# Relative attention: four banks for the rough scores, filler products, and scores ahead of rough scores in two rounds

### Which function is being tuned?

```python
q = (x @ wq).reshape(Bs, Ss, H, HD)
k = (x @ wk).reshape(Bs, Ss, H, HD)
v = (x @ wv).reshape(Bs, Ss, H, HD)
p = (pe @ wp).reshape(2 * Ss - 1, H, HD)
ac = jnp.einsum('bihd,bjhd->bhij', q, k)
bd_full = jnp.einsum('bihd,phd->bhip', q, p)
bd = bd_full[:, :, jnp.arange(Ss)[:, None], rel]
att = jax.nn.softmax((ac + bd) * scale, axis=-1)
attn_out = jnp.einsum('bhij,bjhd->bihd', att, v).reshape(Bs, Ss, Ds) @ wo
src = src + attn_out
```

### What was edited?

Only the first phase is touched. `first.x`, `v`, `y` and `scaled` move into columns of the buffer that later takes the keys, and a third buffer of exponentials is added. Rough scores of turn 0 use two more banks in odd steps. The last rounding rest of the all-head projections moves from VectorE to GpSimd. Filler products (results unused) are added: 8 while turn 0 is split, 1 behind each rough step of turn 0. In the first two rounds the scores stand ahead of the rough scores of turn 1. The wait ahead of a turn's maxima is counted by pair. Weighing values, adding to the residual and the output projection stand one round later.

```diff
-        self.x, self.v, self.y, self.scaled = (halves_of(ph.sb(f"first_{n}", [P, T])) for n in ("x", "v", "y", "scaled"))
+        self.x, self.v, self.y, self.scaled = (halves_of(c.keys[:, T * n:T * n + T]) for n in range(2, 6))
...
+SPLIT_WARM_PRODUCTS = 8
...
-        probs = [ph.sb(f"probs{p}", [P, HG, T]) for p in range(2)]
+        probs = [ph.sb(f"probs{p}", [P, HG, T]) for p in range(3)]
...
+        def rough_banks(u, k):
+            return score_ps if u == 0 and k % 2 else rough_ps
...
+                def low_of_all(n):
+                    pool.wait_ge(all_m, n + 1)
+                    nc.gpsimd.tensor_tensor(all_split[2][:, n], all_rest[:, n], all_split[1][:, n], ALU.subtract).then_inc(all_low, 1)
...
                 turn(0, 0)
                 turn(0, 1)
+                low_of_all(0)
+                low_of_all(1)
+                turn_low(0, 0)
+                turn_low(0, 1)
                 turn(0, 2)
                 turn(0, 3)
-                turn_low(0, 0)
-                turn_low(0, 1)
...
                     for rr in range(2):
-                        if n_rough(u, pair, k, rr) > 2:
-                            pe.wait_ge(maxed, n_rough(u, pair, k, rr) - 2)
-                        nc.tensor.matmul(rough_ps[rr], rot_hi[u % 3][:, 2 * pair + rr, q_tile], angle_hi[:], start=True, stop=False)
+                        before = 2 if u else 4
+                        if n_rough(u, pair, k, rr) > before:
+                            pe.wait_ge(maxed, n_rough(u, pair, k, rr) - before)
+                        nc.tensor.matmul(rough_banks(u, k)[rr], rot_hi[u % 3][:, 2 * pair + rr, q_tile], angle_hi[:], start=True, stop=False)
...
                     if t == 0:
-
-                        pe.wait_ge(halves, HG)
+                        pe.wait_ge(maxed, n_rough(0, 1, NT - 1, 1))
...
-                project_v(0)
+                pe.wait_ge(halves, 1)
+                keep_warm(SPLIT_WARM_PRODUCTS, score_ps[0])
                 turn(0, 2)
                 turn(0, 3)
+                project_v(0)
...
                 for k in range(NT):
                     rough_position(0, 0, k)
                     rough_content(0, 0, k)
+                    keep_warm(1, av_ps)
                 for k in range(NT):
...
+                    keep_warm(1, av_ps)
...
+                            if t == 0 and n < 2:
+                                scores_content(t, j, pair)
+                                scores_position(t, j, pair)
                             rough_position(t + 1, n // NT, n % NT)
                             rough_content(t + 1, n // NT, n % NT)
...
-                            scores_content(t, j, pair)
-                            scores_position(t, j, pair)
+                            if t or n >= 2:
+                                scores_content(t, j, pair)
+                                scores_position(t, j, pair)
...
-                        if n == 2:
-                            if t + 1 < TURNS:
-                                project_v(t + 1)
-                            if t:
-                                project_out(t - 1)
-                        if n == 3:
+                        if n == 2 and t + 1 < TURNS:
+                            project_v(t + 1)
+                        if n == 3 and t:
+                            project_out(t - 1)
+                        if n == 4:
                             weigh_v(t, 0)
-                        if n == 4:
-                            weigh_v(t, 1)
...
-                        if n == 6:
+                        if n == 5:
+                            weigh_v(t, 1)
+                        if n == 7:
                             weigh_v(t, 2)
...
-                    if 4 * t + j >= 2:
-                        act.wait_ge(weighed, 4 * t + j - 1)
+                    if 4 * t + j >= 3:
+                        act.wait_ge(weighed, 4 * t + j - 2)
...
+                narrow(0, 0)
+                narrow(0, 1)
                 middle_of_all(0)
                 middle_of_all(1)
...
-                    if u and pair == 0 and k == 0:
-                        dve.wait_ge(max_turned, 2 * u)
+                    if u and k == 0:
+                        dve.wait_ge(max_turned, 2 * (u - 1) + pair + 1)
...
-                all_less_middle(0)
-                all_less_middle(1)
...
-                        if n == 3 and t:
+                        if n == 4 and t:
                             add(t - 1)
```

More of the change, by code:

```diff
@@ L529, in rough_position @@
                         pe.wait_ge(rest_done, 4)
+                    if (u, pair, k) == (0, 0, 1):
+                        pe.wait_ge(halves, 3)
                     if k == 0:
@@ L544, in rough_content @@
                     for rr in range(2):
-                        nc.tensor.matmul(rough_ps[rr], qs[u][rows_of(rr), pair, q_tile], ks[u][rows_of(rr), pair],
+                        nc.tensor.matmul(rough_banks(u, k)[rr], qs[u][rows_of(rr), pair, q_tile], ks[u][rows_of(rr), pair],
                                          start=False, stop=True).then_inc(rough, 1)
@@ L604, in weigh_v @@
                     for r in range(HG):
-                        last = nc.tensor.matmul(av_ps[32 * r:32 * r + 32, :], vaug[t % 2][:, j, r], probs[j % 2][:, r],
+                        last = nc.tensor.matmul(av_ps[32 * r:32 * r + 32, :], vaug[t % 2][:, j, r], probs[(4 * t + j) % 3][:, r],
                                                 start=(j == 0), stop=(j == NT - 1))
@@ L617, in project_out, with keep_warm @@
                         nc.tensor.matmul(o_ps, wo[:, t], avn[:, cols], start=True, stop=True).then_inc(o_ready, 1)
-                def keep_warm(n):
+                def keep_warm(n, ps):
                     for _ in range(n):
-                        nc.tensor.matmul(misc_ps[:, 0:H], c.ones, first.x[0], start=True, stop=True)
-                keep_warm(FIRST_WARM_PRODUCTS)
+                        nc.tensor.matmul(ps[:, 0:H], c.ones, c.consts[:, 0:2].rearrange("p k n -> p (k n)"), start=True, stop=True)
+                keep_warm(FIRST_WARM_PRODUCTS, misc_ps)
                 pe.wait_ge(w_here, 16)
@@ L724, in exps @@
                 def exps(t, j, pair):
-                    if 4 * t + j >= 2:
-                        act.wait_ge(weighed, 4 * t + j - 1)
+                    if 4 * t + j >= 3:
+                        act.wait_ge(weighed, 4 * t + j - 2)
                     for rr in range(2):
                         act.wait_ge(scored, n_score(t, j, pair, rr))
-                        nc.scalar.activation(probs[j % 2][:, 2 * pair + rr], score_ps[rr], ACT.Exp, scale=SCALE).then_inc(exped, 1)
+                        nc.scalar.activation(probs[(4 * t + j) % 3][:, 2 * pair + rr], score_ps[rr], ACT.Exp, scale=SCALE).then_inc(exped, 1)
                 def copy_av(t):
@@ L753, in _ @@
                 copy_v(0)
-                for r in range(HG):
-                    narrow(0, r)
+                narrow(0, 2)
+                narrow(0, 3)
                 narrow(1, 0)
@@ L800, in all_less_high @@
                     nc.vector.tensor_tensor(all_rest[:, n], all_ps[n], all_split[0][:, n], ALU.subtract).then_inc(all_less_h, 1)
-                def all_less_middle(n):
-                    dve.wait_ge(all_m, n + 1)
-                    nc.vector.tensor_tensor(all_split[2][:, n], all_rest[:, n], all_split[1][:, n], ALU.subtract).then_inc(all_low, 1)
                 def turn(u, s):
@@ L816, in maxima @@
                 def maxima(u, pair, k):
-                    if u and pair == 0 and k == 0:
-                        dve.wait_ge(max_turned, 2 * u)
+                    if u and k == 0:
+                        dve.wait_ge(max_turned, 2 * (u - 1) + pair + 1)
                     for rr in range(2):
                         dve.wait_ge(rough, n_rough(u, pair, k, rr))
-                        nc.vector.tensor_reduce(max_wide[:, k, pair, rr, 8:9], rough_ps[rr], AX_X, ALU.max).then_inc(maxed, 1)
+                        nc.vector.tensor_reduce(max_wide[:, k, pair, rr, 8:9], rough_banks(u, k)[rr], AX_X, ALU.max).then_inc(maxed, 1)
                 def spread_maxima(u, pair):
```

### What does the profiler show before the change?

How to read it: one execution, slowest core, us unless ns; L and a number is a source line. 1 busy time by engine, 2 the same in 40 slices (tenths; PEclk the granted TensorE clock), 3 DMA queues, 4 the chain that set the end, 5 groups by cost and what they waited for, 6 DMA issues and landing times. The chain is left out here.

```text
span 441.3 us, 5659 instructions; the slowest of 8 cores (438.1 to 441.3 us)
## 1 busy us (share of the span) xinstructions
PE 364.3 (83%) x1990; PEld 163.3 (37%) x1990; DVE 260.5 (59%) x483; ACT 221.9 (50%) x477; POOL 149.2 (34%) x151
## 2 busy tenths in 40 slices
PE   2957669989998989789988685995978887969885
PEld 1621123333333222434432232662436642336642
DVE  0286855775537632366887189754866525767522
ACT  2462024435364565479875365413577353587354
POOL 4024234435310000007779335301854300854210
PEclk9975668989999999899999995578998989998989
DMA  7537950000000000295000000000020000120000
GB/s 186 148 107 166 346 137 0 2 0 1 1 1 0 0 2 0 75 294 208 1 0 0 4 0 0 0 1 0 7 66 14 1 0 1 23 60 4 2 0 24
DMA packets 8125, 20.81 MB, mean 47 GB/s; under 512 B 1392, under 2 KB 4976, under 8 KB 7316
## 3 DMA queue, kind: packets, MB, share of 16 engines
q1 hardware_dynamic: 8096, 20.44, 16.3%
HBM read 16.37 MB, written 2.88 MB: 44 GB/s over the span
## 5 line engine op out<-in xcount | busy, mean ns | idle before, releaser
L729 ACT ACTIVATE probs<-psum 128x512 f32<-128x512 f32 x64 | 38.0, 598 | 56.2 <-PE psum L562 49.4
L821 DVE TENSOR_REDUCE max_wide<-psum 128x1 f32<-128x512 f32 x64 | 41.2, 686 | 30.2 <-PE psum L545 17.5
L954 POOL TENSOR_TENSOR hidden_parts<-hidden_gated,hidden_parts 128x512 f16<-128x512 f32 x32 | 38.7, 1234 | 24.8 <-ACT hidden_parts L1023 24.7
L458 POOL TENSOR_TENSOR rot<-turned_halves 128x512 f32<-128x512 f32 x16 | 20.4, 1292 | 47.5 <-DVE turned_halves L813 47.5
L1958 ACT ACTIVATE l_probs<-psum,l_negmax,l_rq 128x128 f32<-128x128 f32 x64 | 28.6, 461 | 10.4 <-DVE l_negmax L2033 8.3
L535 PE MATMUL psum<-angle_hi,rot_hi 128*128 128x512 f16 x64 | 24.5, 444 | 11.3 <-DVE max_wide L821 7.2
L1101 DVE TENSOR_TENSOR hidden_gated<-hidden,psum 128x512 f32<-128x512 f32 x32 | 21.7, 683 | 11.7 <-PE psum L973 6.2
L464 POOL TENSOR_TENSOR rot_lo<-rot,rot_hi 128x512 f16<-128x512 f32 x16 | 18.3, 1153 | 26.8 <-ACT rot_hi L722 26.8
L560 PE MATMUL psum<-rot_hi,angle_hi 128*128 128x512 f16 x64 | 26.0, 406 | 0.3 <-ACT probs L729 0.2
L1691 POOL TENSOR_TENSOR l_probs<-l_probs,l_prob_inverse 128x256 f32<-128x256 f32 x32 | 19.2, 612 | 20.0 <-DVE l_prob_inverse L2038 20.0
L562 PE MATMUL psum<-rot_hi,angle_lo 128*128 128x512 f16 x64 | 25.8, 403 | 0.0
(11 more groups left out here) (331 smaller groups left out, 860.5 us busy)
## 6 DMA issues: line engine op xcount, KB each, us to landing
l_weights<-in_l_weights SPq DMA_DIRECT2D x2, 2075.5 KB, 18.8
keys<-in_keys SPq DMA_DIRECT2D x1, 2048.0 KB, 12.7
values<-in_values SPq DMA_DIRECT2D x1, 2048.0 KB, 19.2
values<-values SPq DMA_DIRECT2D x14, 128.0 KB, 2.3
l_consts<-in_l_consts SPq DMA_DIRECT2D x1, 1104.0 KB, 9.3
ss_weights<-in_ss_weights SPq DMA_DIRECT2D x1, 812.0 KB
q_slots<-values SPq DMA_DIRECT2D x6, 128.0 KB, 2.0
k_slots<-values SPq DMA_DIRECT2D x6, 128.0 KB, 1.9
```

Of the source, the lines that this page charges most:

```text
L458: nc.gpsimd.tensor_tensor(rot[:, r], half[:, r // 2, r % 2, 0], half[:, r // 2, r % 2, 1], ALU.add).then_inc(rot_ready, 1)
L729: nc.scalar.activation(probs[j % 2][:, 2 * pair + rr], score_ps[rr], ACT.Exp, scale=SCALE).then_inc(exped, 1)
L821: nc.vector.tensor_reduce(max_wide[:, k, pair, rr, 8:9], rough_ps[rr], AX_X, ALU.max).then_inc(maxed, 1)
L954: nc.gpsimd.tensor_tensor(hg_parts[x % (BEHIND + 1)][:, 1], hg[x % BEHIND][:], hg_parts[x % (BEHIND + 1)][:, 0], ALU.subtract).then_inc(lo ...
```

### How fast was the old version?

| | before |
|---|---|
| device time, median of 3 (range) | 443.61 us (442.5 to 443.72) |
| profiled execution, its own time | 443.04 us |
| span of the slowest core, core 7 (all cores 438.1 to 441.3) | 441.3 us |
| busy in the span: PE, DVE, ACT, POOL | 364.3, 260.5, 221.9, 149.2 us |
| mean granted TensorE clock of core 7 | 0.903 |

### What was predicted before the run?

TensorE was taken as the limit from 130 us, a TensorE-VectorE ping-pong as the limit ahead of the first rounds. Terms 6.2 + 1 - 1 + 2.7 + 1 = 9.9, about 9.6 us, gave 434.0 us (427.5 to 440.0).

### Faster or slower?

Faster: a run takes 3.6% less time than it did.

The changed kernel takes 426.84 us (426.5 to 427.16) against 443.06 us before (the median of four executions; the forecast started from 443.61 us, the median of the three known then), a ratio of 0.964 with an interval of 0.9616 to 0.9664: faster by 16.2 us. The profiled execution took 427.16 us, its slowest core (core 6) has a span of 425.4 us, 15.9 us less than the slowest before; PE 362.0, DVE 260.3, ACT 221.0 and POOL 151.7 us are busy in it. Each engine is busy for as long as it was, within 2.5 us; what went is waiting.

A forecast was written before the change was run, and what follows sets the result against it.

The forecast's parts named there:

- the term for the later rounds: Rounds after the first two: TensorE work stays, three buffers and the later weighing close perhaps 1 us of gaps.
- Four banks worth 6.2 us: Rough steps ahead of the first rounds: TensorE refills while VectorE reduces, saving about five waits of 1.24 us, 6.2 us.
- Fillers and the first two rounds: First two rounds: fillers close the 4.9 us gap; with the clock held only in part, 10.7 shrinks to some 8, 2.7 gained.
- The reordered lists ahead of the rough scores: VectorE's list before the second pair's turning: 1 us gained by moving work to GpSimd, 1 off for later writes and adds.
- Scores ahead of the rough scores: First two rounds: scores placed first need not wait for turn 1's 16-bit parts; counted within the 2.7 us.
- The way to the slower side: Ahead of the first rounds: clock near 0.5, fillers cost double, second pair's turning about 3 us later, 446.5 us; slower 0.05.

### Why the direction was right and the size too small

The time was forecast as 434.0 us (427.5 to 440.0) and is 426.84: 16.2 us won, 9.6 forecast. Of the 17.1 us won in the phase (mean of the cores), 6.9 lie in the rounds from the third on. They come from two changes of order: the output projection and the residual add stand one round later, and VectorE's maxima of a pair wait only for the transpose of the same pair in the turn before, no longer for both (the finer wait). The other 10.2 us lie ahead of the third round, where the parts of the change overlap.

**The step that failed is the term for the later rounds.** The prediction saw TensorE busy 18.76 of 20 us at full clock between 130 and 150 us, called it the limit there, and gave "perhaps 1 us of gaps" to the rounds from the third on, for three buffers of exponentials and the later weighing of values. They became 6.9 us shorter (102.52 to 95.58 us, mean of the cores), and this is the largest single part of the gain. With only these later-round lines undone the changed kernel took 432.87 us, and the stretch 102.08 us again; with these lines alone added to the kernel before the stretch was 95.59 us. Two lines that the term does not name share it: with the output projection and the residual add put back by one round the stretch was 3.05 us longer, and with the maxima waiting for both transposes again 3.34 us. Together that is 6.4 of the 6.5 us that all the lines cost, which leaves almost nothing for the buffers and the weighing. Part of the 6.9 us is the clock: on the five cores where it never fell the kernel before took 101.9 us there, so 6.3 us are won at full clock, and the other 0.6 us are the fall on three cores, which took 103.6 us. The rows were at hand: a window that is 94% busy has 1.24 us in 20 to give, and the later rounds last over 100 us. From the third round to the end of the phase, the slowest core's TensorE stood 4.1 us for the normalised values and 2.0 us for the maxima before, and 1.0 and 0.2 us after. In the trace the products run in the order of TensorE's list, so a stand for another engine holds up all that comes behind it; the change moved other work in front of one wait and took a needless condition from the other. With the 0.5 us for the turned halves that also went, these waits shrink by 5.4 us, while that for `rot_hi` grows from 0.2 to 1.2; what makes up the rest of the 6.4 us is not shown.

The Trainium skill's "Perfetto Trace Analysis", section "Identifying Performance Opportunities", advises, once the engine that matters is known, to look for the gaps between its slices within the stretch at hand and to find which wait makes each. By that rule the two waits above were the ones to add up, and the runs agree with it: restored one at a time they bring 3.05 and 3.34 us back.

**Four banks worth 6.2 us: the size came out by luck.** Ahead of the first round VectorE takes the maxima of the rough scores in two PSUM banks, then stands until TensorE has refilled them. The prediction took five such stands at 1.24 us each, all of them cured by two more banks. The trace before (core 7) has five, but of 1.27, 1.24, 1.24, 0.38 and 0.62 us, 4.75 us in all:

```profile
36.56 1.29 DVE L821 TENSOR_REDUCE max_wide<-psum 128x1 f32<-128x512 f32 x2 [1.27 <-PE psum L545]
...
44.14 1.29 DVE L821 TENSOR_REDUCE max_wide<-psum 128x1 f32<-128x512 f32 x2 [1.24 <-PE psum L545]
...
46.67 1.29 DVE L821 TENSOR_REDUCE max_wide<-psum 128x1 f32<-128x512 f32 x2 [0.38 <-PE psum L545]
...
49.17 1.29 DVE L821 TENSOR_REDUCE max_wide<-psum 128x1 f32<-128x512 f32 x2 [0.62 <-PE psum L545]
```

From the first rough product to the first scores 6.1 us were won, but with two banks restored and all else changed the kernel took 425.34 us and that stretch 17.90 us for 17.99. Without the fillers it was 17.75 us. Without both it was 20.48 us, and with the scores behind the rough scores again 21.39 us. So of the 6.1 us fillers and banks together make 2.5, and the scores ahead of the rough scores 3.4. Fillers and banks are two cures for one ping-pong: the fillers hold the clock at the upper level, so the refill costs VectorE 0.8 us instead of 1.24, or the banks let the refill run behind the reductions even at the lower level. The prediction summed the waits of one engine and did not ask what would end last next: with four banks VectorE runs through six reductions and then TensorE stands 1.50 us for the second pair's `rot_hi`. On the three cores whose clock stayed at 1.00 behind that stand, four banks won 0.7 us (17.2 for 17.9 us with two); on the five where it fell they lost up to 0.8 us.

The same page of the Trainium skill, "Perfetto Trace Analysis", says that a gap which repeats on an engine that should be full can mean too few PSUM buffers. That reading fits the runs only in part: more banks helped where the clock was low, and in the mean did nothing where the fillers kept it up.

**Fillers and the first two rounds: some 8 us forecast, 8.12 measured, for reasons that hold in part.** The gain is 1.99 us and not the 2.7 forecast, as the mean before was 10.11 us and the forecast took the slowest core's 10.7. Without the fillers alone these two rounds took 10.05 us, so the fillers do what was expected of them here. The clock was said to be held only in part; it was 0.91 to 1.00 on the cores from 31.8 to 50 us, against 0.59 to 0.78 without the fillers. But the scores ahead of the rough scores, the other reason given, do not shorten these rounds, and the finer wait of the maxima, which was not counted, does: with the coarse wait again they took 8.64 us, and the kernel before with the new later-round lines alone, this wait among them, took 6.94 us, without fillers and at a granted clock of 0.75 (core 0, 58 to 65.6 us).

On core 7 before, the clock was at the lower level, 0.50, from 31.5 to 35 us, right behind a stand of 4.95 us; with the fillers in that stand it was 1.00 on all cores, and without them in the changed kernel 0.50 to 0.52. In the Trainium skill, "TensorE: Matmul & The Clock Gate", Part 1, the chip sets the share of clock pulses that reach the array by how busy it has recently been. These rows agree with it.

**Scores ahead of the rough scores.** Counted within the same term; put behind again they cost 1.35 us up to the third round, as the first scores come 3.4 us later and the two rounds take 2.0 us less.

**The reordered lists ahead of the rough scores: forecast 1 - 1 = 0, measured 2.1 us.** The forecast looked at the second pair only: 1 us for the work that VectorE hands to GpSimd, less 1 us for later work of other engines. Its turning does start 1.3 us earlier behind the first projection (12.06 for 13.37 us). What had no term is the first pair's rounding to 16 bits. The first rough product comes 12.23 us behind the first projection, 14.36 before, and neither fillers nor banks have a hand in it (12.56 us without both). In ScalarE's timeline that rounding starts 13.06 us behind the first projection before, last in its list behind the copy of `v_aug` (33.69 less 20.63), and 10.19 us behind it after (29.71 less 19.52). That this order makes the 2.1 us is read from the traces; it was not tried alone. First the row before, then after:

```profile
33.69 1.14 ACT L722 ACTIVATE rot_hi<-rot 128x512 f16<-128x512 f32 x2
```

```profile
29.71 1.37 ACT L742 ACTIVATE rot_hi<-rot 128x512 f16<-128x512 f32 x2
```

**The way to the slower side** (fillers at twice their time in a low clock, 446.5 us) did not come: where they stand the clock was mostly up, and taking them out cost 2.2 us.

What stays open: the pieces tried one by one ahead of the third round (lists 2.1, fillers and banks together 4.0, scores ahead 1.35, finer wait 0.6 us) make 8.1 of the 10.2 us won there. The other 2 us were not isolated. What a piece is worth depends on which others are there: with fillers and banks in place the finer wait is worth 0.6 us in this part, and in the kernel before, the later-round lines that hold it took 3.2 us from the first two rounds alone.

### What carries over to other kernels?

A stage at 94% of its limiting engine is not finished: multiply the missing share by the length of the stage (here 6% of 102.5 us, some 6.4 us, where 6.3 were won at full clock), and list that engine's waits over the whole of it before giving it a token term. Then ask of each wait what could stand in front of it in the list, and whether every semaphore value it names is needed; here each of the two was worth about 3 us for a few moved lines. Where two parts of a change cure the same wait, neither shows in a run without it, so take both away before calling one of them idle or the cause: here fillers and extra banks cost at most 2 us each up to the third round, and 4.0 us together.

### What did the runs show of the hardware?

The clock falls on some cores and not on others at the same place of the same program. In the later rounds of the kernel before, TensorE stood 0.79 us for the maxima in the second turn on all cores, and 0.21 and 0.48 us more for VectorE right behind; a few us later the granted clock from 95 to 100 us was 0.66, 0.66 and 0.68 on cores 1, 6 and 7, and 1.00 on the five others. It shows in the stretch: 103.6 us on core 7 and 101.9 on core 0. With the later rounds put back in the changed kernel it fell on one core of eight (103.5 us against 101.9). Ahead of the first scores of the changed kernel, TensorE stands alike for `rot_hi` on cores 3 and 6 (1.49 and 1.50 us), at a clock of 1.00 from 31.8 to 40 us on both; from 42 to 44 us the clock was 1.00 on core 3 and 0.50 on core 6. Why it falls on one core and not on another is not shown. These are core 7's windows on both sides of its fall in the later rounds; with the stand gone after the change, no core falls there.

```profile
91.00:95.00 4.00, 3.01 (x19) 0.98 (x17) 1.41 (x3) 2.30 (x4) 0.77 (x1) 1.00 0.00 0
95.00:100.00 5.00, 4.52 (x14) 1.72 (x15) 4.07 (x7) 1.20 (x2) 0.39 (x1) 0.68 0.00 0
```
